# Queries spread over their zero-padded layout by four transfers, experts chosen in odd turns, row sends behind the second norm's root

## What was changed

The zero-padded queries' two tensors (high and low half) become one, `qp`, with the head pair ahead of the half. ScalarE and VectorE no longer write each of the four 32-partition strips into it with an instruction of its own: each writes its half of all queries in one instruction to `q_hl`, and SyncE copies the four strips into `qp` by four transfers a tile (32 partitions, 1 KB each). The matmuls of the row maximum, whose weights were two head pairs at once, take one head pair each and write half of the output's partitions. VectorE's `choose` goes from the end of even turns to the middle of odd turns, its `route` to the next even turn, and `ln1_stats` and `q_lo` change places in the turn. GpSimd sends rows one turn later, after `ln2` and not before it; `weights_lo` goes up in the turn, and the loop has one more turn.

```diff
-LAST = NT + 6
+LAST = NT + 7
...
-    qp_h = sb("qp_h", [P, 2, NB, KC, NQ, L], F16)
-    qp_l = sb("qp_l", [P, 2, NB, KC, NQ, L], F16)
+    qp = sb("qp", [P, 2, NQ, 2, KC, NB, L], F16)
+    q_hl = sb("q_hl", [P, 2, D], F16)
...
+        def spread_q(t):
+
+            need_alone(sp, sp_passed, S["q_l_ready"], t.n + 1)
+            need_alone(sp, sp_passed, S["scored"], t.n - 1)
+            if t.n == 0:
+                sp.wait_ge(q_cleared, 1)
+            for g in range(NQ):
+                part = slice(g * 2 * HD, (g + 1) * 2 * HD)
+                sp.dma_start(qp[part, t.par, g, :, :, :, :].rearrange("p n c b l -> p (n c b l)"),
+                             q_hl[part, :, :].rearrange("p n x -> p (n x)")).then_inc(q_spread[t.par], 16)
...
         def turn(j, s):
+            if Tile(j, s - 1).live:
+                spread_q(Tile(j, s - 1))
             if Tile(j, s + 2).live:
                 load_ctx(Tile(j, s + 2))
             if Tile(j, s + 1).live and (not isinstance(j, int) or j * SKEW + s + 1 >= 2):
                 load_weights(Tile(j, s + 1))
-            if Tile(j, s).live:
-                spread_v(Tile(j, s))
+            if Tile(j, s - 1).live:
+                spread_v(Tile(j, s - 1))
...
-        def send(t):
+        def set_ids(t):
 
             need_alone(pool, pool_passed, S["row2_ready"], t.n + 1)
             pool.tensor_copy(row[:, :, t.slot, D:D + 1].bitcast(I32), result_row[:, :, bass.ds(t.n, 1)]
                              ).then_inc(S["ids_set"], 1)
+
+        def send(t):
+
             need_alone(pool, pool_passed, S["ids_set"], t.n + 1)
...
             if Tile(j, s).live:
                 qk_rms(Tile(j, s))
+            if Tile(j, s).live:
+                weights_lo(Tile(j, s))
             if s % 2 == 0 and Tile(j, s - 6).live:
                 weights(Tile(j, s - 6), Tile(j, s - 5), (s - 6) // 2 % 2)
-            if Tile(j, s - 6).live:
-                send(Tile(j, s - 6))
+            if Tile(j, s - 7).live:
+                set_ids(Tile(j, s - 7))
             if Tile(j, s - 3).live:
                 ln2(Tile(j, s - 3))
-            if Tile(j, s).live:
-                weights_lo(Tile(j, s))
+            if Tile(j, s - 7).live:
+                send(Tile(j, s - 7))
...
         def q_hi(t):
             act.wait_ge(S["q_transposed"], t.n + 1)
-            if t.first:
-                act.wait_ge(q_cleared, 2)
-            need(act, S["scored"], t.n - 1)
-            for g in range(NQ):
-                act.copy(q_part(qp_h, t, g), q_bank(g)).then_inc(S["q_h_ready"], 1)
+            if t.n >= 1:
+                act.wait_ge(q_spread[1 - t.par], (t.n + 1) // 2 * 16 * NQ)
+            act.copy(q_hl[:, 0, :], kq_bank[:, 0:D]).then_inc(S["q_h_ready"], 1)
...
         def q_lo(t):
-            dve.wait_ge(S["q_h_ready"], NQ * t.n + NQ)
-            need(dve, S["scored"], t.n - 1)
-            for g in range(NQ):
-                dve.tensor_tensor(q_part(qp_l, t, g), q_bank(g), q_part(qp_h, t, g), ALU.subtract
-                                  ).then_inc(S["q_l_ready"], 1)
+            dve.wait_ge(S["q_h_ready"], t.n + 1)
+            dve.tensor_tensor(q_hl[:, 1, :], kq_bank[:, 0:D], q_hl[:, 0, :], ALU.subtract
+                              ).then_inc(S["q_l_ready"], 1)
...
                 find_max(tile(2))
-            if ahead:
-                n = j * SKEW + s + 2 if isinstance(j, int) else None
-                ln1_stats(ahead, {2: x_second, 8: x_third, 9: x_rest}.get(n))
-            if tile(2).live:
                 neg_max_hi(tile(2))
             if tile(3).live:
                 invert_sums(tile(3))
             if tile(2).live:
                 neg_max_lo(tile(2))
+            if tile(1).live:
+                q_lo(tile(1))
             if tile(3).live:
                 normalise(tile(3))
             if ahead:
+                n = j * SKEW + s + 2 if isinstance(j, int) else None
+                ln1_stats(ahead, {2: x_second, 8: x_third, 9: x_rest}.get(n))
                 ln1_mean(ahead)
-            if tile(1).live:
-                q_lo(tile(1))
...
             if s % 2 == 1 and tile(5).live:
-                route(tile(5), tile(4), (s - 5) // 2 % 2)
+                a = tile(5)
+                a.first = isinstance(j, int) and a.n == 0
+                choose(a, tile(4), (s - 5) // 2 % 2)
+            if s % 2 == 0 and tile(6).live:
+                route(tile(6), tile(5), (s - 6) // 2 % 2)
...
-            if s % 2 == 0 and tile(4).live:
-                a = tile(4)
-                a.first = isinstance(j, int) and a.n == 0
-                choose(a, tile(3), (s - 4) // 2 % 2)
...
             pe.wait_ge(S["k_h_ready"], t.n + 1)
-            pe.wait_ge(S["q_h_ready"], NQ * t.n + NQ)
+            pe.wait_ge(q_spread[t.par], (t.twins + 1) * 16 * NQ)
...
-                        ins = pe.matmul(score_bank[:, at:at + P], flat(qp_h[:, t.par, b, c, 2 * gh:2 * gh + 2, :]),
-                                        flat(kp[:, t.par, 0, b, c, :, :]), start=True, stop=True)
+                        for m in range(2):
+                            ins = pe.matmul(score_bank[m * L:(m + 1) * L, at:at + P], qp[:, t.par, 2 * gh + m, 0, c, b, :],
+                                            flat(kp[:, t.par, 0, b, c, :, :]), start=True, stop=True)
...
-                    q_h, q_l = (flat(q[:, t.par, b, c, :, :]) for q in (qp_h, qp_l))
+                    q_h, q_l = (qp[:, t.par, :, n, c, b, :] for n in range(2))
...
-            if s % 2 == 1 and tile(5).live:
-                count_rows(tile(5).pair, (s - 5) // 2 % 2, static and i == 5)
+            if s % 2 == 0 and tile(6).live:
+                count_rows(tile(6).pair, (s - 6) // 2 % 2, static and i == 6)
```

More of the change, by code:

```diff
@@ L224, in k_parts @@
         return kp[:, t.par, part].rearrange("p b c q l -> p (c q) b l")
[L226 to L231, removed]
     x_first, x_second, x_third, x_rest = sem("x_first"), sem("x_second"), sem("x_third"), sem("x_rest")
@@ L239, in build_in @@
     we_loaded = [sem(f"we_loaded{p}") for p in range(2)]
+    q_spread = [sem(f"q_spread{p}") for p in range(2)]
     v_spread = [sem(f"v_spread{p}") for p in range(2)]
@@ L518, in _ @@
         assert done[0] == SETUP_POOL, done[0]
-        for q in (qp_h, qp_l):
-            pool.memset(q[:, :, :, :, :, :].rearrange("p u b c g l -> p (u b c g l)").bitcast(F32), 0.0
-                        ).then_inc(q_cleared, 1)
+        pool.memset(qp[:, :, :, :, :, :, :].rearrange("p u g n c b l -> p (u g n c b l)").bitcast(F32), 0.0
+                    ).then_inc(q_cleared, 1)
         turns_sp(pool, turn)
@@ L654, in turn @@
             if tile(1).live:
-                t = tile(1)
-                t.first = isinstance(j, int) and t.n == 0
-                q_hi(t)
+                q_hi(tile(1))
             if tile(2).live:
@@ L1129, in tr_x @@
             need(pe, S["xt_l_ready"], t.n)
-            if t.slot % 2 == 0:
+            if t.slot % 2 == 1:
                 need(pe, R["filled_new"], t.pair - 2)
@@ L1138, in tr_k @@
             pe.wait_ge(S["kn_ready"], t.n + 1)
-            need(pe, S["q_l_ready"], NQ * t.n)
+            need(pe, S["q_l_ready"], t.n)
             for c in range(KC):
@@ L1219, in score @@
             pe.wait_ge(S["k_l_ready"], t.n + 1)
-            pe.wait_ge(S["q_l_ready"], NQ * t.n + NQ)
             pe.wait_ge(S["max_found"], t.n + 1)
```

## The computation

```python
# x, ctx: (64, 64, 256); 16 heads of 16; 8 experts, 2 a token, inner size 176
def layer(x, ctx):
    x = x + cross_attention(layernorm(x), ctx)
    return x + experts(layernorm(x))

def cross_attention(x, ctx):          # context is 64 long: all of it is "image"
    q = rms_norm(x @ q_w.T + q_b, norm_q_w)      # norm over all 256
    k = rms_norm(ctx @ k_w.T + k_b, norm_k_w)
    v = ctx @ v_w.T + v_b
    p = softmax(q_heads @ k_heads.T / 4)         # for each batch and head, 64 x 64
    return heads_joined(p @ v_heads) @ o_w.T + o_b

def experts(x):                       # x: (4096, 256)
    top, sel = top_k(softmax(x @ gate_w.T), 2)
    w = top / top.sum()
    return sum over the two experts e of  w_e * ((silu(x @ g_e.T) * (x @ u_e.T)) @ w2_e.T)
```

## Where the time went without the edit

| what | value |
|---|---|
| time, median of 3 runs | 543.46 us (541.93 to 543.87) |
| the profiled execution's time; its span | 539.4 us; 537.6 us |
| busy, share of span: PE, DVE, ACT, POOL | 81%, 77%, 60%, 56% |
| 200 to 250 us: busy PE, DVE, ACT, POOL | 46.07, 45.69, 37.80, 38.37 us of 50 |
| 300 to 350 us: busy PE | 25.08 us of 50 |
| L564 ACT, qp_h, x128 | 46.4 us busy |
| L841 DVE, qp_l, x128 | 52.9 us busy |
| L457 POOL, row sends, x64 | 65.9 us busy, 36.2 us idle just before them |

### One profiled run, no edit

The page is one execution under the profiler, slowest core; times in us unless marked ns, Lnnn a source line. Parts: engine busy times, 40 slices in busy tenths (PEclk is TensorE's granted clock), DMA queues, the critical chain, the costliest instruction groups (busy, mean ns, idle before and its releaser), DMA issues.

```text
span 537.6 us, 14646 instructions
## 1 busy us (share of the span) xinstructions
PE 435.5 (81%) x4120; PEld 390.2 (73%) x4120; DVE 413.3 (77%) x1359; ACT 320.1 (60%) x934; POOL 303.4 (56%) x531
## 2 busy tenths in 40 slices
PE   1879899899999999999999861499999999999100
PEld 1668778787877887788878651399999999998000
DVE  7448998999999999999998965176777776766384
ACT  5367778777876787777777620265656666565000
POOL 6634377777777777777776646134445443544200
PEclk9879999999999999999999985599999999999655
DMA  7231442222222222223231114524344343431599
GB/s 225 65 113 43 132 142 75 81 79 80 78 75 82 75 84 74 85 65 89 68 95 53 51 41 129 148 73 131 116 124 130 116 128 119 122 116 60 182 404 351
DMA packets 49559, 60.51 MB, mean 113 GB/s; under 512 B 7615, under 2 KB 43082, under 8 KB 49482
## 3 DMA queue, kind: packets, MB, share of 16 engines
q1 hardware_dynamic: 38026, 38.00, 24.3%
q0 software_dynamic: 6528, 16.86, 9.1%
q10 hardware_dynamic: 4928, 4.72, 2.5%
HBM read 32.86 MB, written 23.27 MB: 104 GB/s over the span
## 4 chain that ended last, share of the span: by engine, by line
PE 68%; DVE 13%; DMA 5%; issue 5%; POOL 3%; SPq 3%; ACT 2%; POOLq 0%; DVEq 0%; ACTq 0%
PE bank L1117 13%; PE bank L1118 11%; PE bank L1119 11%; PE bank L1335 4%; DMA we_l<-expert_out 4%; PE bank L1125 3%; PE bank L1177 3%; PE bank L1231 2%; PE bank L1227 2%; PE bank L1229 2%; PE bank L1228 2%; PE bank L1150 2%; DVE late L835 2%; PE bank L1364 2%; PE bank L1365 2%
## 5 line engine op out<-in xcount | busy, mean ns | idle before, releaser
L527 POOL DMA_INDIRECT expert_out<-probs,late x72 | 70.0, 972 | 93.1 <-ACT probs L720 92.0
L457 POOL DMA_INDIRECT sorted_rows<-row,place_i x64 | 65.9, 1030 | 36.2 <-POOL row L451 25.3
L564 ACT CAST qp_h<-bank 32x256 f16<-32x256 f32 x128 | 46.4, 363 | 31.4 <-PE bank L1150 29.0
L841 DVE TENSOR_TENSOR qp_l<-bank,qp_h 32x256 f16<-32x256 f32 x128 | 52.9, 413 | 4.9 <-ACT qp_h L564 1.9
L1117 PE MATMUL bank<-we_h,xt_h 128*128 x144 | 53.6, 372 | 0.1
L1075 DVE SCALAR_TENSOR_TENSOR probs<-xn,late,bank 128x128 f32<-128x128 f32 x72 | 25.0, 348 | 35.6 <-ACT xn L708 35.6
L708 ACT ACTIVATE xn<-bank 128x176 f32<-128x176 f32 x72 | 22.8, 317 | 42.0 <-PE bank L1119 42.0
L1118 PE MATMUL bank<-we_l,xt_h 128*128 x144 | 47.2, 328 | 0.0
L1119 PE MATMUL bank<-we_h,xt_l 128*128 x144 | 47.1, 327 | 0.0
L1067 DVE TENSOR_TENSOR xt_l<-bank,xt_h 128x256 fp32r<-128x256 f32 x72 | 30.6, 425 | 20.3 <-ACT xt_h L702 16.1
L1335 PE MATMUL bank<-ident,late 128*128 128x128 f32 x144 | 30.7, 296 | 17.4 <-DMA late<-sorted_rows 15.7
(11 more groups left out here) (199 smaller groups left out, 1602.5 us busy)
## 6 DMA issues: line engine op xcount, KB each, us to landing
late<-sorted_rows SPq DMA_DIRECT2D x72, 129.0 KB, 2.1
we_f<-w_exp SPq DMA_DIRECT2D x32, 152.0 KB, 2.4
v_bd<-v_sb SPq DMA_DIRECT2D x128, 34.0 KB, 1.9
ctx_in<-ctx_t SPq DMA_DIRECT2D x32, 128.0 KB, 2.3
we_h<-expert_out SPq DMA_DIRECT2D x8, 512.0 KB, 6.8
we_l<-expert_out SPq DMA_DIRECT2D x8, 512.0 KB, 15.5
x<-x SPq DMA_DIRECT2D x3, 1024.0 KB, 5.8
out<-we_h ACTq DMA_DIRECT2D x8, 256.0 KB, 13.0
```

The source lines that it names most:

```text
L457: pool.indirect_dma_start(sorted_rows, bass.IndirectOffsetOnAxis(ap=place_i[:, t.slot // 2, k, t.par:t.par + 1], axis=0), row[:, k, t.slot ...
L527: pool.indirect_dma_start(expert_out, bass.IndirectOffsetOnAxis(ap=hs[:, r, D:D + 1].bitcast(U32), axis=0), y_sb[:, r % YRING, :], None, b ...
L564: act.copy(q_part(qp_h, t, g), q_bank(g)).then_inc(S["q_h_ready"], 1)
L841: dve.tensor_tensor(q_part(qp_l, t, g), q_bank(g), q_part(qp_h, t, g), ALU.subtract).then_inc(S["q_l_ready"], 1)
```

## On the chip

Change in run time: +3.8%.

The changed kernel takes 563.5 us (median of 4 runs, 562.94 to 565.61) against 543.66 us before (4 runs): ratio 1.0379, 95% interval 1.0345 to 1.0414. It is slower by 3.8%.

What follows compares the result with a forecast made beforehand. The prediction took TensorE to set the pace of the loop over the tiles. Its terms, -18 + 10 + 4.5 = -3.5 us, gave 540.0 us, with a range of 530 to 549 us.

Steps and rivals of the forecast that it cites:

- The keys' wait: In the tile loop, nearly all of TensorE's 20.7 us wait for VectorE's low half of the keys goes: -18 us.
- Sixteen matmuls for eight in the row maximum: In the loop's row maximum, sixteen matmuls replace eight: 14 us over 32 tiles at twice the cost, +10 us with overlap.
- The drain: After the loop, GpSimd's last root precedes five tiles' row sends instead of three: up to 6.5 us, counted as +4.5 us.
- The queries' transfers: In the loop, they have about 2 us to spare before the next turn needs the queries: no cost.
- The other side: In the loop, matmuls cost +14, GpSimd sets the pace, half the wait stays: about 551 us; slower by over 0.5%: 0.25.

## Review

### Why the prediction was wrong

The forecast was 540.0 us, 3.5 us faster, with 530 to 549 us as its range; measured were 563.5 us, 19.8 us more than the 543.66 of before.

**The step that failed: the new place of the row sends was counted in the drain only.** The forecast took the loop to be bound by TensorE alone and let GpSimd's order in only as a rival, by GpSimd's load. It left out a wait that stands in the code beside the diff: the rows lie in a ring of four, and the writing of a tile's rows waits for the sends of the tile four back. Before the change those sends left two turns ahead of the writing. After it they leave one turn later, and in that turn GpSimd first takes the root of the newest tile, whose residual ends the turn. So the sends wait for the newest tile's residual, the writing of that tile's rows waits, through the ring, for those sends to land, and the next residual stands behind that writing on VectorE. This is a closed loop, of 9.6 and 10.5 us in the two turns looked at; the mean turn went from 8.92 to 9.54 us, and the last residual starts 19.1 us later. It is the main cause of the measured outcome. VectorE's waits for the row sends in the changed kernel are 61.6 us, and with the changed kernel altered only to have six places in the ring it took 536.97 us, 1.0% less than the kernel before beside it (542.39). With the sends' new place alone put into the old kernel it took 569.37 us.

**The keys' wait, -18 us.** The forecast was that moving the choice of experts away from the end of even turns takes nearly all of TensorE's 20.7 us wait for the keys' low half. Right in kind: the wait is 7.0 us in the changed kernel and at most 6.8 us with six places, so about 14 us went. In the changed kernel VectorE's wait for the sends set the length of the turn, and the gain does not show in the time.

**Sixteen matmuls for eight in the row maximum, +10 us.** Wrong in size: sixteen took 0.64 us where eight took 0.61. The sixteen write the two halves of the output's partitions in turn, and two of them together cost about what one of the eight did. The page "TensorEngine Tiling (Array Packing)" of the Trainium skill, section Key Properties, states that different tiles can load weights and multiply in parallel; this trace agrees for the matmuls themselves, with 0.04 us for each of the sixteen against 0.08 for each of the eight. What the new form did cost is a pause ahead of it that the forecast did not have: the stretch around the row maximum grew from 0.76 to 0.95 us, an estimated 6 us of TensorE's time over 32 tiles. What makes the pause was not tried. With 6 us in place of 10 the forecast would have been 536.0 us, further off.

**The drain, +4.5 us.** The forecast had five tiles' row sends in place of three behind the last root. It came near in size, but in part by luck: the drain grew by 5.8 us, and its chain ran another way, through VectorE's wait of 5.24 us for the ring ahead of the last choice and then through the plan of the slots. With six places the way forecast is seen: the chain is the row of sends behind the last root, and the drain is 6.4 us longer than before.

**The queries' transfers, no cost.** This held: TensorE waited 1.3 us in all for them in the changed kernel. The 2 us to spare that were given as the reason stand in none of the rows.

**The other side, 551 us, by GpSimd's order.** This rival had GpSimd, with the root and the sends ahead of the key's scale, set the pace. Its own terms (half of the 20.7 us kept, 14 for the matmuls, 4.5 for the drain) add up to 551.6 us, outside the range that was given. The mechanism is there, at a smaller price: with six places the chain runs through GpSimd's root and sends to the key's scale, and TensorE waits 9.1 us for the scaled keys (3.8 before), yet the kernel is faster than before. With the sends ahead of the root and four places it took 549.81 us, 7.4 us more than the kernel before. There VectorE's wait for the ring is down to 3.9 us, TensorE has pauses inside a group of matmuls, and ScalarE's copy of the queries waits 15.0 us in 6 times for something that the profile does not name; what makes the 7.4 us was not settled.

### What to carry to other kernels

When a transfer that frees a buffer is moved later, count the buffer's places against the new distance in turns, before anything else: the wait sits where the buffer is written next, on an engine that the diff may not touch. Then ask what the transfer now waits for in its engine's program order. If that goes back to the work that waits for the buffer, the loop is closed and the turn cannot be shorter than its round trip, whatever the busy shares say. Here two more places opened it.

### What the runs showed that was not expected

Two matmuls with 64 weight columns each, into the lower and the upper half of the output's partitions, took hardly longer than one with 128: sixteen in 0.64 us against eight in 0.61. The pause ahead of them was not expected either: TensorE's weight loads stood idle there for 10.5 us in 32 times, against 0.5 us in 2 times ahead of the eight.

The landing of the row sends has two lengths in the changed kernel's chain: 2.51 us behind the second send in one turn, 4.32 in the next, 4.17 and 4.08 in two turns after 204 us, and in those last two the row instruction of VectorE behind it took 0.76 and 0.86 us where 0.41 is usual. What makes the long ones was not tried.
